# Value products of four key tiles in one stretch, one rope table, and all instruction orders anew

### What is the reference?

```python
c_kv = x @ W_dkv + b_dkv;  v = c_kv @ W_uv + b_uv        # 16 heads of 32
c_q = x @ W_dq + b_dq
q = rotary(c_q @ W_qr + b_qr);  k = rotary(x @ W_kr + b_kr)
attn = softmax(q k^T / sqrt(32));  out = (attn @ v) @ W_o + b_o

x = fwht(x * SU_ug) / 64                                  # Walsh-Hadamard transforms
x = silu(x @ W_gate.T * s_gate) * (x @ W_up.T * s_up)     # inner width 2048
x = fwht(x * SU_dp) / 64 @ W_down.T * s_down
```

### Which lines change?

The halves of the probabilities get tensors of their own, four buffers of high halves and three of low ones. The value products of four key tiles (one group, one half of the queries) are issued as `av.n.0` (high and low halves of the first tile, high halves of the other three) and `av.n.1` (low halves of the other three), where each of `av_done` comes with a tile's low halves. The number and form of matmuls stay. The rope table is kept once, with the scale of k; for q the rotation becomes eight `scalar_tensor_tensor` instructions of 128 columns instead of two `tensor_tensor` of 512. The orders of all engines, in the start and in the steady state, and the banks of the work pieces (`MIDDLE`, `UPPER`) are rewritten; below are that of PE in the steady state and the first line of the load queue's in the start.

```diff
-PB = 3
+HB, LB = 4, 3
...
-        up.8@-1 smax.2.10 smax.2.11 down.5@-1 st.23 st.24 proj.3.0 down.6@-1 st.25 proj.3.1 av.10 av.11
-        smax.2.12 smax.2.13 down.7@-1 smax.2.14 smax.2.15 gate.9@-1 st.26 st.27 down.8@-1 up.9@-1 gate.10@-1
-        st.28 st.29 up.10@-1 av.12 av.13 gate.11@-1 up.11@-1 st.30 st.31 st.32 gate.12@-1 up.12@-1 st.33
-        down.9@-1 down.10@-1 av.14 av.15 st.34 st.35 gate.13@-1 up.13@-1 st.36 smax.3.0 smax.3.1 gate.14@-1
-        up.14@-1 st.37 down.11@-1 av.16 av.17 smax.3.2 st.38 st.39 gate.15@-1 up.15@-1 smax.3.3 c.1@1 smax.3.4
-        down.12@-1 smax.3.5 smax.3.6 smax.3.7 av.18 av.19 st.40 st.41 c.0@1 down.13@-1 smax.3.8 down.14@-1
-        smax.3.9 smax.3.10 smax.3.11 down.15@-1 st.42 st.43 proj.0.0@1 proj.0.1@1 av.20 smax.3.12 smax.3.13
-        gate.16@-1 smax.3.14 smax.3.15 up.16@-1 gate.17@-1 st.44 st.45 up.17@-1 gate.18@-1 up.18@-1 st.46 st.47
-        av.21 av.22 gate.19@-1 up.19@-1 st.48 st.49 st.50 down.16@-1 down.17@-1 av.23 st.51 gate.20@-1 up.20@-1
-        smax.0.0@1 smax.0.1@1 smax.0.2@1 gate.21@-1 up.21@-1 smax.0.3@1 smax.0.4@1 st.52 down.18@-1 down.19@-1
-        smax.0.5@1 smax.0.6@1 av.24 av.25 st.53 gate.22@-1 up.22@-1 st.54 st.55 smax.0.7@1 down.20@-1 down.21@-1
-        st.56 st.57 smax.0.8@1 gate.23@-1 av.26 av.27 smax.0.9@1 smax.0.10@1 proj.1.0@1 smax.0.11@1 st.58
-        up.23@-1 st.59 gate.24@-1 st.60 proj.1.1@1 up.24@-1 down.22@-1 av.28 st.61 gate.25@-1 up.25@-1
-        gate.26@-1 up.26@-1 smax.0.12@1 st.62 st.63 down.23@-1 down.24@-1 smax.0.13@1 smax.0.14@1 smax.0.15@1
-        av.29 av.30 av.31 v.0@1 v.1@1 gate.27@-1 v.2@1 up.27@-1 v.3@1 gate.28@-1 up.28@-1 st.0@1 st.1@1
-        down.25@-1 down.26@-1 st.2@1 st.3@1 gate.29@-1 o.0 smax.1.0@1 smax.1.1@1 down.27@-1 up.29@-1 av.0@1
-        av.1@1 smax.1.2@1 smax.1.3@1 o.1 st.4@1 st.5@1 gate.30@-1 up.30@-1 smax.1.4@1 smax.1.5@1 down.28@-1
-        st.6@1 st.7@1 o.2 smax.1.6@1 smax.1.7@1 av.2@1 av.3@1 gate.31@-1 up.31@-1 o.3 st.8@1 st.9@1 down.29@-1
-        down.30@-1 smax.1.8@1 down.31@-1 smax.1.9@1 smax.1.10@1 proj.2.0@1 smax.1.11@1 gate.0 st.10@1 proj.2.1@1
-        st.11@1 up.0 gate.1 smax.1.12@1 smax.1.13@1 up.1 smax.1.14@1 smax.1.15@1 av.4@1 av.5@1 gate.2 up.2
-        st.12@1 st.13@1 st.14@1 gate.3 up.3 down.0 st.15@1 st.16@1 down.1 gate.4 up.4 gate.5 up.5 st.17@1 av.6@1
-        av.7@1 st.18@1 st.19@1 st.20@1 down.2 gate.6 st.21@1 smax.2.0@1 up.6 gate.7 smax.2.1@1 smax.2.2@1 av.8@1
-        av.9@1 smax.2.3@1 smax.2.4@1 smax.2.5@1 down.3 smax.2.6@1 smax.2.7@1 down.4 smax.2.8@1 smax.2.9@1
-        st.22@1 up.7 gate.8
+        up.7@-1 smax.2.5 smax.2.6 gate.8@-1 smax.2.7 smax.2.8 smax.2.9 up.8@-1 st.22 gate.9@-1 st.23 smax.2.10
+        av.2.0 proj.3.0 st.24 av.2.1 down.6@-1 st.25 down.7@-1 smax.2.11 smax.2.12 down.8@-1 smax.2.13 smax.2.14
+        smax.2.15 up.9@-1 st.26 proj.3.1 st.27 gate.10@-1 up.10@-1 st.28 gate.11@-1 st.29 up.11@-1 gate.12@-1
+        st.30 st.31 up.12@-1 st.32 av.3.0 av.3.1 st.33 down.9@-1 st.34 gate.13@-1 up.13@-1 st.35 st.36
+        down.10@-1 smax.3.0 down.11@-1 st.37 st.38 gate.14@-1 up.14@-1 st.39 av.4.0 smax.3.1 smax.3.2 smax.3.3
+        down.12@-1 smax.3.4 av.4.1 smax.3.5 c.1@1 gate.15@-1 st.40 smax.3.6 up.15@-1 c.0@1 down.13@-1 smax.3.7
+        smax.3.8 down.14@-1 st.41 smax.3.9 smax.3.10 down.15@-1 st.42 smax.3.11 proj.0.0@1 gate.16@-1 st.43
+        smax.3.12 smax.3.13 up.16@-1 smax.3.14 smax.3.15 gate.17@-1 proj.0.1@1 st.44 st.45 up.17@-1 gate.18@-1
+        up.18@-1 st.46 gate.19@-1 st.47 up.19@-1 av.5.0 av.5.1 gate.20@-1 st.48 st.49 st.50 up.20@-1 gate.21@-1
+        st.51 down.16@-1 down.17@-1 smax.0.0@1 smax.0.1@1 smax.0.2@1 up.21@-1 st.52 proj.1.0@1 smax.0.3@1
+        smax.0.4@1 down.18@-1 down.19@-1 st.53 smax.0.5@1 smax.0.6@1 gate.22@-1 st.54 st.55 st.56 up.22@-1
+        av.6.0 av.6.1 st.57 smax.0.7@1 down.20@-1 smax.0.8@1 down.21@-1 smax.0.9@1 smax.0.10@1 smax.0.11@1
+        gate.23@-1 st.58 st.59 up.23@-1 gate.24@-1 st.60 up.24@-1 st.61 st.62 gate.25@-1 up.25@-1 proj.1.1@1
+        st.63 av.7.0 down.22@-1 down.23@-1 smax.0.12@1 smax.0.13@1 gate.26@-1 smax.0.14@1 smax.0.15@1 down.24@-1
+        av.7.1 v.0@1 v.1@1 up.26@-1 v.2@1 v.3@1 gate.27@-1 up.27@-1 st.0@1 st.1@1 gate.28@-1 up.28@-1 st.2@1
+        down.25@-1 st.3@1 o.0 st.4@1 smax.1.0@1 gate.29@-1 o.1 st.5@1 up.29@-1 smax.1.1@1 smax.1.2@1 down.26@-1
+        down.27@-1 o.2 smax.1.3@1 st.6@1 gate.30@-1 st.7@1 av.0.0@1 up.30@-1 proj.2.0@1 gate.31@-1 up.31@-1
+        smax.1.4@1 smax.1.5@1 down.28@-1 av.0.1@1 smax.1.6@1 smax.1.7@1 smax.1.8@1 down.29@-1 o.3 down.30@-1
+        down.31@-1 smax.1.9@1 smax.1.10@1 gate.0 up.0 gate.1 st.8@1 up.1 st.9@1 gate.2 smax.1.11@1 proj.2.1@1
+        up.2 smax.1.12@1 st.10@1 smax.1.13@1 gate.3 up.3 st.11@1 smax.1.14@1 smax.1.15@1 down.0 st.12@1 st.13@1
+        st.14@1 down.1 gate.4 up.4 gate.5 st.15@1 av.1.0@1 up.5 st.16@1 av.1.1@1 st.17@1 st.18@1 down.2 down.3
+        st.19@1 gate.6 st.20@1 st.21@1 up.6 gate.7 smax.2.0@1 smax.2.1@1 down.4 down.5 smax.2.2@1 smax.2.3@1
+        smax.2.4@1
...
-        xl.0 xl.1 lda.4 lda.2 ldv.2 xl.2 xl.3 lda.3 lda.1 lda.5 ldx.0 ldv.0 lda.0 ldx.1 ln1.0 xl.0@1 ln1.1 ldx.2
+        xl.0 xl.1 xl.2 xl.3 lda.4 lda.2 ldv.2 lda.3 lda.1 lda.5 ldx.0 ldv.0 lda.0 ldx.1 ln1.0 xl.0@1 ln1.1 ldx.2
...
-        rope = sb("rope", [P, 2, 2, T, DH], F32)
+        rope = sb("rope", [P, 2, T, DH], F32)
-        pr = sb("pr", [P, PB, 2, HG, HALF], F16)
+        p_hi16 = sb("p_hi16", [P, HB, HG, HALF], F16)
+        p_lo16 = sb("p_lo16", [P, LB, HG, HALF], F16)
...
-        def p_buf(b, U):
-
-            return (NU * b + U) % PB
+        def hi_buf(b, U):
+
+            return p_hi16[:, (NU * b + U) % HB]
+
+        def lo_buf(b, U):
+
+            return p_lo16[:, (NU * b + U) % LB]
...
-            def av(b, U):
-                g, u = divmod(U, 2 * T)
-                kt = u % T
-                pe.wait_ge(*st_freed.at(b, U))
-                pe.wait_ge(*p_low.at(b, U))
-                if kt == 0:
-                    pe.wait_ge(*o_scaled.at(b, U // T - 1))
-                if U == 0:
-                    pe.wait_ge(*v_freed.at(b, T - 1))
-                for i, (pv, pp) in enumerate(PASSES):
+            def weigh(b, U, pp):
+
+                kt, g = U % T, U // (2 * T)
+                p = (hi_buf, lo_buf)[pp](b, U)
+                for pv in range(2 - pp):
                     for h in range(HG):
                         head = (g * HG + h) * DH
-                        nc.tensor.matmul(o_acc[h * DH:(h + 1) * DH, :], v[:, kt, pv, head:head + DH],
-                                         pr[:, p_buf(b, U), pp, h, :], start=kt == 0 and i == 0, stop=True,
-                                         skip_group_check=True)
-                for pp in range(2):
-                    for h in range(HG):
-                        mm = nc.tensor.matmul(den_acc[h * DH:(h + 1) * DH, :], ones[:], pr[:, p_buf(b, U), pp, h, :],
-                                              start=False, stop=True, skip_group_check=True)
-                mm.then_inc(av_done.sem, 1)
+                        nc.tensor.matmul(o_acc[h * DH:(h + 1) * DH, :], v[:, kt, pv, head:head + DH], p[:, h, :],
+                                         start=kt == 0 and pp == 0 and pv == 0, stop=True, skip_group_check=True)
+                for h in range(HG):
+                    mm = nc.tensor.matmul(den_acc[h * DH:(h + 1) * DH, :], ones[:], p[:, h, :],
+                                          start=False, stop=True, skip_group_check=True)
+                return mm
+
+            def av(b, n, late):
+
+                if not late:
+                    pe.wait_ge(*o_scaled.at(b, n - 1))
+                if n == 0 and not late:
+                    pe.wait_ge(*v_freed.at(b, T - 1))
+                for U, part in (((0, 0), (0, 1), (1, 0), (2, 0), (3, 0)), ((1, 1), (2, 1), (3, 1)))[late]:
+                    U += T * n
+                    if part == 0:
+                        pe.wait_ge(*p_hi.at(b, 2 * U + 1))
+                    else:
+                        pe.wait_ge(*st_freed.at(b, U))
+                        pe.wait_ge(*p_low.at(b, U))
+                    mm = weigh(b, U, part)
+                    if part:
+                        mm.then_inc(av_done.sem, 1)
...
-            loads += [(rope[:, n % 2, n // 2], a["rope"][n].rearrange("(t p) d -> p t d", p=P)) for n in range(4)]
+            loads += [(rope[:, n], a["rope"][n].rearrange("(t p) d -> p t d", p=P)) for n in range(2)]
...
-                if first(b) and U < 2:
+                if first(b) and U < HB:
                     sc.wait_ge(a_rows, 2)
-                sc.wait_ge(*av_done.at(b, U - PB))
-                nc.scalar.activation(pr[:, p_buf(b, U), 0, 2 * j:2 * j + 2, :].rearrange("p h q -> p (h q)"), work[k], ACT.Exp,
+                sc.wait_ge(*av_done.at(b, U - HB))
+                nc.scalar.activation(hi_buf(b, U)[:, 2 * j:2 * j + 2, :].rearrange("p h q -> p (h q)"), work[k], ACT.Exp,
```

(106 more changed lines are left out.)

220 lines of the change are left out of this document (68 added, 152 removed), and 10 rows, old and new, of tables (MIDDLE, UPPER).

### What does the profiler show before the change?

How to read it: one execution, slowest core, us unless ns; L and a number is a source line. 1 busy time by engine, 2 the same in 40 slices (tenths; PEclk the granted TensorE clock), 3 DMA queues, 4 the chain that set the end, 5 groups by cost and what they waited for, 6 DMA issues and landing times.

```text
span 1944.8 us, 45513 instructions
## 1 busy us (share of the span) xinstructions
PE 1845.8 (95%) x18248; PEld 1282.4 (66%) x18248; DVE 1263.3 (65%) x2477; ACT 1159.8 (60%) x2003; POOL 940.5 (48%) x990
## 2 busy tenths in 40 slices
...
GB/s 245 248 99 132 157 55 61 99 142 93 72 88 145 91 98 126 98 126 99 89 114 142 87 73 93 135 100 99 118 106 126 99 88 107 112 76 77 119 84 71
DMA packets 353009, 213.23 MB, mean 110 GB/s; under 512 B 285216, under 2 KB 286496, under 8 KB 351776
## 3 DMA queue, kind: packets, MB, share of 16 engines
...
## 4 chain that ended last, share of the span: by engine, by line
PE 73%; DVE 8%; ACT 6%; POOL 4%; issue 4%; DMA 3%; SPq 1%; POOLq 0%; ACTq 0%; DVEq 0%
PE ps L900 29%; PE ps L925 15%; PE ps L846 5%; PE ps L836 5%; PE ps L857 5%; PE ps L873 4%; PE ps L892 2%; PE ps L747 2%; PE ps L878 2%; DVE mx L1385 2%; PE ps L805 2%; ACT pr L1076 1%; POOL rs L1470 1%; DMA qT<-tok 1%; POOL pr L1496 1%
## 5 line engine op out<-in xcount | busy, mean ns | idle before, releaser
L1076 ACT ACTIVATE pr<-ps,exp_scale 128x512 f16<-128x512 f32 x512 | 352.0, 688 | 262.1 <-PE ps L857 252.9
L1496 POOL TENSOR_TENSOR pr<-p,pr 128x512 f16<-128x512 f32 x256 | 296.4, 1158 | 326.5 <-ACT p L1082 326.4
L1385 DVE TENSOR_REDUCE mx<-ps 128x1 f32<-128x512 f32 x512 | 333.2, 683 | 97.7 <-PE ps L846 95.6
L900 PE MATMUL ps<-x2T,gate_w 128*128 128x256 f16 x3072 | 377.5, 273 | 0.0
L900 PE MATMUL ps<-x2T,up_w 128*128 128x256 f16 x3072 | 377.2, 273 | 0.0
L925 PE MATMUL ps<-room 128*128 128x512 f16 x1536 | 363.4, 379 | 0.2
L1399 DVE TENSOR_TENSOR pr<-ps,pr 128x512 f16<-128x512 f32 x256 | 176.1, 688 | 257.8 <-ACT ps L1087 257.5
L900 PEld LDWEIGHTS ps<-x2T,gate_w 128*128 128x128 f16 x3072 | 298.1, 98 | 56.7 <-issue 4.4
L900 PEld LDWEIGHTS ps<-x2T,up_w 128*128 128x128 f16 x3072 | 300.2, 98 | 43.2
L1524 POOL TENSOR_TENSOR room<-room 128x256 f16<-128x256 f32 x256 | 170.9, 676 | 273.2 <-ACT room L1112 272.9
L925 PEld LDWEIGHTS ps<-room 128*128 128x128 f16 x1536 | 148.4, 98 | 158.3 <-POOL room L1524 6.2
...
## 6 DMA issues: line engine op xcount, KB each, us to landing
room<-down_mid SPq DMA_DIRECT2D x256, 256.0 KB, 3.0
...
```

Source lines behind the costliest of these rows:

```text
L900: mm = nc.tensor.matmul(ffn_ps[i % 2][:, half * HALF:(half + 1) * HALF], weights[:, chunks[j // 4], kt, pw, j % 4 * P:(j % 4 + 1) * P], x2 ...
L1076: nc.scalar.activation(pr[:, p_buf(b, U), 0, 2 * j:2 * j + 2, :].rearrange("p h q -> p (h q)"), work[k], ACT.Exp, scale=exp_scale[:, 0:1]) ...
L1385: nc.vector.tensor_reduce(mx[:, t, h:h + 1], work[k], AX.X, ALU.max).then_inc(sm_freed.sem, 1)
L1496: nc.gpsimd.tensor_tensor(lo, p32[:], hi, ALU.subtract).then_inc(p_low.sem, 1)
```

### What were the times without the change?

| | |
|---|---|
| time, median of 3 | 1949.24 us |
| profiled execution: its time, its span | 1946.86 us, 1944.8 us |
| PE busy | 1845.8 us (95%) |
| DVE, ACT, POOL busy | 1263.3 us (65%), 1159.8 us (60%), 940.5 us (48%) |
| PE in the chain that ended last | 73% |
| PE's longest single wait | 26.8 us, in the start |

### Did it help?

Change in run time: -0.26%.

The kernel after the change takes 1944.48 us (median of 11 runs, 1942.76 to 1946.69), the one before 1949.36 us (11 runs, 1947.98 to 1953.51). The ratio is 0.9974 with a 95% interval of 0.9966 to 0.9982: 4.9 us less. The profiled executions took 1942.76 and 1946.86 us, with spans of 1940.8 and 1944.8 us, so the two traces have 4.0 us to explain.

A forecast was written before the change was run, and what follows sets the result against it. The prediction took TensorE to bound the steady state, busy 198.80 of 200 us. From 1949.2 us it took 6.4 for fewer tile visits and 2 for the start, giving about 1941 us, range 1930 to 1955 us.

The forecast's parts named there:

- TensorE bounds the steady state, so only fewer or faster stretches of matmuls can shorten the time: Steady state: TensorE is busy 198.80 of 200 us at full clock; the other three engines have 65 us and more to spare.
- A visit to the 128x32 tiles costs 0.2 us, and there are four fewer a batch: Steady state, TensorE's switches to value-product tiles and back: 17 visits a batch become 13, over 8 batches 6.4 us less.
- The eight short rope instructions lie off the path, since VectorE has room: q's rotation on VectorE: the eight short instructions lengthen that engine's work, but it has room; no time was added for them.
- 2 us from the start: Start: input-row loads issued ahead of the weights and two table loads dropped; 2 us allowed, with as much doubt.
- The strongest way to the other side: four tiles coupled by the buffers, half a microsecond in each stretch, 32 us: Steady state: high buffers free later, stalling exponentials, score pieces and TensorE over 64 stretches; 32 us back, about 1975 us.

### Why the time came close and the reasons did not

**The main cause.** The 4.9 us (4.0 between the two profiled executions) are what two larger terms leave, and a smaller one: the start is 12.1 us shorter at equal work of TensorE, the six batches after it 1.8 us longer each, some 11 us, and the last batch 2.7 us shorter. Of the start's gain some 9 us fall at one place, where two short VectorE instructions no longer wait for GpSimd's long ones; moving one GpSimd instruction away from them, in the kernel before, gave 4.2 of these. The steady state loses because TensorE's waits grew by 2.6 us a batch, against 0.8 us that fewer visits to the 128x32 tiles save. The prediction had 6.4 us from the steady state and 2 from the start: 1941 us, with a range of 1930 to 1955. The time, 1944.5 us, lies in that range and the direction was right (0.26% faster, 0.18 to 0.34 by the interval, so just past the 0.2% that it set), but the gain came from the other stage. That the sum came close is luck: a gain and a loss that it did not have, of about 10 us each, nearly cancelled.

**TensorE bounds the steady state, so only fewer or faster stretches of matmuls can shorten the time.** This step failed. Busy for 198.80 of 200 us does mean that little can be won by less waiting, but it was read as if waiting could not grow either. VectorE, ScalarE and GpSimd had 65 us and more to spare in 200, and that is their average room; each works through its entries in a written order, and TensorE waits for the one entry that comes late. With all orders rewritten, the waits of a batch rose from 2.37 to 4.95 us. Moving a single VectorE entry of the changed kernel (`gelu.2`, the feed-forward's activation, ahead of the two instructions that write row maxima) took its period from 212.7 to 211.8 us and its time from 1944.5 to 1938.6 us, with no matmul changed. The new waits beyond that one are read from the trace; no run removed them with a gain.

**A visit to the 128x32 tiles costs 0.2 us, and there are four fewer a batch.** Right: 0.096 us entering and 0.10 us leaving, at every visit in both kernels, so 0.8 us a batch; the two traces have 139 and 105 visits in all, which makes 6.7 us. That term exists, and it is paid for by the 2.6 us of new waits. Going back to the old steady orders, 17 visits and all, with the new start and the new buffers kept, gave a period of 211.3 us, against 212.7 with 13 visits: what four visits save was less than what the order that came with them costs.

**The eight short rope instructions lie off the path, since VectorE has room.** Wrong, by up to 0.4 us a batch. Four instructions of 128x128 take 0.87 us where one of 128x512 took 0.67, twice for q; TensorE waited for q's rotation before and does still, 0.97 us a batch then and 1.16 us now. With the new start and buffers but the old steady orders it waited 1.35 us, and that 0.4 us is all that the period there (211.3 us) has above the kernel before: VectorE's room elsewhere in the batch did not help. Undoing the rotation alone was not tried.

**2 us from the start.** Mis-sized by about 10 us, and put in the wrong place. About 9 of the 12 us come not from the loads but from one place some 250 us in. There the old order ran two tiny row-maxima writes of VectorE beside two GpSimd subtractions of 4.1 us, and the writes took 5.87 us instead of 0.45, with an up-weight piece that TensorE waited 6.01 us for behind them. Moving one of the subtractions one place forward in the kernel before, and nothing else, brought the writes back to 0.44 us, gained 4.2 us at that place in the trace and 2.8 us of time (1.2 to 4.9). That settles 4.2 of the 9. The other 4 to 5 us stay open: moving two ScalarE blocks as well won 5.5 us at the place and lost 4.0 right behind it, with a time of 1949.7 us, no less than the 1949.7 of the kernel before on the same chip, so they belong to the new order as a whole or to a part of it that was not tried alone. For the loads themselves the runs allow the 2 us and don't show them: at 125 us of work the four kernels with the new start stood between 3.3 us ahead of the kernel before and 1.4 behind, the three others with the old start 2.9 to 7.0 us behind it.

**The strongest way to the other side: four tiles coupled by the buffers, half a microsecond in each stretch, 32 us (which makes 1973 us, not 1975).** The coupling is real, in another buffer and far smaller. TensorE waits not for high halves but for the fourth tile's low half, since there are three low buffers and one comes free only after the first half of the stretch: 0.92 us a batch in three of the eight stretches, none worth noting in the others. Splitting those three stretches removed these waits, and cost 1.0 us a batch in sum: three more visits took 0.6 us, and one later end held back a division on VectorE and, behind it, an activation that TensorE then waited 1.21 us for. A fourth low buffer was not tried.

**The last batch.** It is 2.7 us shorter, with the same matmuls. Which of the changes does that was not tested.
